# First-layer attention scores contracted in four 32-row groups, with one set of score banks

**Profiler page.** How to read it: one execution, slowest core, us unless ns; L and a number is a source line. 1 busy time by engine, 2 the same in 40 slices (tenths; PEclk the granted TensorE clock), 3 DMA queues, 4 the chain that set the end, 5 groups by cost and what they waited for, 6 DMA issues and landing times.

```text
span 1118.8 us, 24415 instructions
## 1 busy us (share of the span) xinstructions
PE 1007.5 (90%) x6840; PEld 891.8 (80%) x6841; DVE 641.7 (57%) x1874; ACT 461.0 (41%) x1088; POOL 310.0 (28%) x523
## 2 busy tenths in 40 slices
PE   4999999999999964999999999958999999929995
PEld 3788888888888854999999999837888888827774
DVE  2667777777777643333323333136899989745552
ACT  1344444444444412444454444413444434306663
POOL 3111212212221131222222223110133323235774
PEclk9999999999999956999999999979999999758998
DMA  6112211123111004110111101021122221032331
GB/s 189 51 51 77 93 59 59 59 70 102 64 59 50 11 24 113 39 33 30 38 34 38 33 29 32 5 78 34 50 68 68 68 65 59 20 91 80 101 104 37
DMA packets 57099, 66.10 MB, mean 59 GB/s; under 512 B 12894, under 2 KB 50903, under 8 KB 57056
## 3 DMA queue, kind: packets, MB, share of 16 engines
q1 hardware_dynamic: 48176, 46.77, 14.3%
q0 software_dynamic: 6816, 16.86, 4.2%
q10 hardware_dynamic: 2064, 1.98, 0.6%
HBM read 45.69 MB, written 21.72 MB: 60 GB/s over the span
## 4 chain that ended last, share of the span: by engine, by line
PE 71%; DVE 14%; issue 7%; POOL 2%; ACT 2%; DMA 1%; DVEq 1%; ACTq 1%; SPq 0%; POOLq 0%
PE ps L947 16%; PE ps L958 15%; PE ps L778 10%; PE ps L755 7%; PE ps L724 5%; PE ps L764 4%; PE ps L736 2%; DVE scratch L1062 2%; PE ps L797 2%; PE ps L739 2%; DVE scratch L1058 2%; DVE scratch L1034 2%; PE ps L822 2%; PE ps L933 1%; PE ps L810 1%
## 5 line engine op out<-in xcount | busy, mean ns | idle before, releaser
L947 PEld LDWEIGHTS ps<-scratch 128*128 128x128 f32 x1560 | 186.4, 195 | 17.3 <-issue 8.2
L947 PE MATMUL ps<-scratch 128*128 128x128 f32 x1560 | 193.3, 280 | 3.9 <-ACT scratch L663 3.0
L778 PEld LDWEIGHTS ps<-scratch 77*128 77x128 f32 x1536 | 189.0, 197 | 6.0 <-DVE scratch L1076 1.6
L778 PE MATMUL ps<-scratch 77*128 77x17 f32 (+1 forms) x1536 | 185.1, 267 | 1.0 <-DVE scratch L1076 0.5
L958 PE MATMUL ps<-w2sb,scratch 128*128 x780 | 185.0, 384 | 0.5 <-ACT scratch L671 0.5
L958 PEld LDWEIGHTS ps<-w2sb,scratch 128*128 128x128 f32 x780 | 142.2, 190 | 22.6 <-issue 1.8
L671 ACT ACTIVATE scratch<-ps,b1T 128x128 f32<-128x128 f32 x390 | 109.4, 379 | 115.7 <-PE ps L958 115.5
L420 POOL TENSOR_TENSOR scratch<-scratch,eps 128x1 f32<-128x1 f32 (+1 forms) x142 | 26.6, 187 | 415.9 <-DVE scratch L1014 143.2
L755 PE MATMUL ps<-scratch 128*128 128x308 f32 x384 | 124.9, 450 | 8.4 <-DVE scratch L1034 6.0
L552 ACT ACTIVATE scratch<-ps 77x512 f32<-77x512 f32 x192 | 103.5, 589 | 48.8 <-PE ps L764 47.7
L1318 DVE TENSOR_SCALAR scratch<-scratch 128x256 f32<-128x256 f32 x78 | 32.3, 414 | 152.2 <-PE ps L933 139.4
(11 more groups left out here) (141 smaller groups left out, 1301.5 us busy)
## 6 DMA issues: line engine op xcount, KB each, us to landing
scratch<-slot_rows SPq DMA_DIRECT2D x78, 129.0 KB, 2.1
w1sb<-in_L_ffn_w_dram SPq DMA_DIRECT2D x16, 512.0 KB, 4.4
w2sb<-in_L_ffn_w_dram SPq DMA_DIRECT2D x16, 512.0 KB, 5.2
xres<-in_x_dram SPq DMA_DIRECT2D x16, 256.0 KB, 5.0
xres<-x_between_layers SPq DMA_DIRECT2D x16, 256.0 KB, 2.7
scratch<-in_ctx_dram SPq DMA_DIRECT2D x32, 77.0 KB
w1sb<-in_L_ffn_W_dram SPq DMA_DIRECT2D x16, 128.0 KB, 2.1
w2sb<-in_L_ffn_W_dram SPq DMA_DIRECT2D x16, 128.0 KB, 2.1
```

The costliest lines, as they stand in the source:

```text
L778: ins = pe.matmul(ps[:, 6, h * (d + 1):(h + 1) * (d + 1)], pt_sb[g][:, k, :], vaug[:, h * (d + 1):(h + 1) * (d + 1)], start=True, stop=True)
L947: ins = pe.matmul(ps[:, 2 * r + n // 4, (n % 4) * P:(n % 4 + 1) * P], w1_tile[:, k, n * P:(n + 1) * P], f_xT[:, k, :], start=(k == 0), sto ...
```

**Old kernel.**

| | before |
|---|---|
| median of three executions | 1123.42 us |
| the three executions | 1117.48, 1124.66, 1123.42 us |
| span of the profiled execution | 1118.8 us |
| busy in the span: TensorE, its weight loads | 1007.5 us (90%), 891.8 us (80%) |
| busy in the span: VectorE, ScalarE, GpSimd | 641.7 us (57%), 461.0 us (41%), 310.0 us (28%) |
| mean granted TensorE clock | 0.943 of full speed |
| TensorE busy from 60 to 430 us, in the first layer's attention | 345.47 us of 370 us, clock 0.95 |
| chain that ended last, by engine | TensorE 71%, VectorE 14%, issue 7% |

**Reference program.**

```python
qry = (attend_from @ w_q + b_q).reshape(B, S, H, d)      # H = 16, d = 16
kv = attend_to @ w_kv + b_kv
key, val = jnp.split(kv, 2, axis=-1)                     # Z = 77 rows, 16 heads
logits = jnp.einsum('bshd,bzhd->bhsz', qry, key)
logits = logits - jnp.triu(jnp.ones((S, Z))) * MASK_VAL
attn = jax.nn.softmax(logits, axis=-1)
out = jnp.einsum('bhsz,bzhd->bshd', attn, val).reshape(B, S, F)
return out @ w_out + b_out
```

**Patch.** Each tile's scores of all 16 heads are made by one call, `score_tile`. It goes over the two feature blocks and four groups of 32 rows; each product contracts the 32 rows of two heads and gives 2 x 77 columns, and group g writes bank g. `kbd` shrinks to two heads' columns in each block, with a mask that splits each 32 rows into two halves. Both units of a tile now read four banks that the next tile's scores overwrite. The second layer keeps its scheme. In TensorE's order `score_tile(b, 1)` stands after the transposes of unit 1 and the routing, and `score_tile(b + 1, 0)` after the transposes of unit 3. In VectorE's order unit 2 moves behind the next batch's normalised input and the residual. ScalarE's order is not changed. The heads of a unit are other ones than before.

```diff
@@ -129,6 +129,7 @@
         tg = sb("tg", [P, 4])
         ident = sb("ident", [P, P])
         headmask = {0: sb("headmask0", [P, 8]), 1: sb("headmask1", [P, 4])}
+        half_of, pair_of = sb("half_of", [P, 4]), sb("pair_of", [P, 2])
         maskneg = sb("maskneg", [P, TPB, Z])
         wr = sb("wr", [P, NC, E])
         brb = sb("brb", [P, E])
@@ -168,7 +169,7 @@
         (xhat, xT, ctxs, cT, qT, kbd, vaug, vnext, p0, p1, pt0, pt1, attn, attnT, xst, mv, veps, rstd, mx, rinv,
 
          r_x, r_st, r_mv, r_veps, r_rstd, lg, is_top, slot_of, tmax, tmax2, slot_f
-         ) = carve([P, TPB, D], [P, NC, S], [Z, D], [P, NC, Z], [P, NC, S], [P, NC, 8 * Z], [Z, 16 * 17], [Z, 16 * 17],
+         ) = carve([P, TPB, D], [P, NC, S], [Z, D], [P, NC, Z], [P, NC, S], [P, NC, HG * Z], [Z, 16 * 17], [Z, 16 * 17],
                    [P, 2, GZ], [P, 2, GZ], [Z, HG, P], [Z, HG, P], [P, D], [P, NC, P],
                    [P, TPB, 6], [P, TPB, 2], [P, TPB], [P, TPB], [P, 2 * HG], [P, 16],
                    [P, TPB, D], [P, TPB, 6], [P, TPB, 2], [P, TPB], [P, TPB], [P, TPB, E], [P, TPB, E], [P, TPB, E],
@@ -399,6 +400,8 @@
                                         fill=0.0, base=0, channel_multiplier=1))
                 link(pool.affine_select(headmask[L][:], headmask[L][:], pattern=[[d, n]], compare_op=ALU.is_ge,
                                         fill=0.0, base=d - 1, channel_multiplier=-1))
+            link(pool.tensor_tensor(half_of[:], headmask[0][:, 0:4], headmask[0][:, 4:8], ALU.add))
+            link(pool.tensor_tensor(pair_of[:], half_of[:, 0:2], half_of[:, 2:4], ALU.add))
 
             pool.affine_select(maskneg[:, 0, :], maskneg[:, 0, :], pattern=[[-1, Z]], compare_op=ALU.is_gt,
                                fill=-ATT[0]["mask_val"], base=0, channel_multiplier=1).then_inc(const_made, 1)
@@ -745,15 +748,25 @@
                         pe.wait_ge(A["kbd_done", L], b + 1)
                         pe.wait_ge(A["q_sb", L], b + 1)
                     wait(pe, A["sub_done", L], n - 1)
-                    if L == 0 and u == 1:
-                        wait(pe, R["lg_done", L], b - 2)
                     for g in range(2):
-                        if L == 0:
-                            lhs, rhs = qT[:, u % 2, (u // 2) * P:(u // 2 + 1) * P], kbd[:, u % 2, g * GZ:(g + 1) * GZ]
-                        else:
-                            lhs, rhs = qT[:, g, u * P:(u + 1) * P], kbd[:, g, 0:GZ]
+                        lhs, rhs = qT[:, g, u * P:(u + 1) * P], kbd[:, g, 0:GZ]
                         ins = pe.matmul(ps[:, 2 * buf + g, 0:GZ], lhs, rhs, start=True, stop=True)
                     ins.then_inc(A["s_ps", L], 1)
+
+                def score_tile(b, j):
+
+                    if j == 0:
+                        pe.wait_ge(A["kbd_done", 0], b + 1)
+                        pe.wait_ge(A["q_sb", 0], b + 1)
+                    wait(pe, A["sub_done", 0], U * b + 2 * j)
+                    if j == 0:
+                        wait(pe, R["lg_done", 0], b - 2)
+                    for c in range(NC):
+                        for g in range(4):
+                            rows = slice(32 * g, 32 * g + 32)
+                            ins = pe.matmul(ps[:, g, c * 2 * Z:(c + 1) * 2 * Z], qT[rows, c, j * P:(j + 1) * P],
+                                            kbd[rows, c, 0:2 * Z], start=True, stop=True)
+                    ins.then_inc(A["s_ps", 0], 2)
 
                 def turn_p(b, u):
                     n = U * b + u
@@ -774,7 +787,7 @@
                     for g in range(2):
                         pe.wait_ge(A["pt_sb", L], 2 * n + g + 1)
                         for k in range(HG):
-                            h = (u % 2) * 8 + g * HG + k if L == 0 else g * HG + k
+                            h = (k // 2) * 8 + (2 * (u % 2) + g) * 2 + k % 2 if L == 0 else g * HG + k
                             ins = pe.matmul(ps[:, 6, h * (d + 1):(h + 1) * (d + 1)], pt_sb[g][:, k, :],
                                             vaug[:, h * (d + 1):(h + 1) * (d + 1)], start=True, stop=True)
                     ins.then_inc(A["av_ps", L], 1)
@@ -837,8 +850,11 @@
                 project_kv(0)
                 turn_x(0)
                 project_q(0)
-                scores(0, 0)
-                scores(0, 1)
+                if L == 0:
+                    score_tile(0, 0)
+                else:
+                    scores(0, 0)
+                    scores(0, 1)
                 pe.wait_ge(bias_loaded, 16 * 4 * (L + 1))
                 for n in range(HIDDEN[L] // P):
                     ins = pe.transpose(ps[:, 6, n * E:(n + 1) * E], b1_rows[L][:, n * P:(n + 1) * P], ident[0:E, 0:E])
@@ -854,7 +870,6 @@
                 def batch0(b, _r, _m):
                     nxt, past = before(b, NB - 1), not isinstance(b, int) or b > 0
                     turn_p(b, 0)
-                    scores(b, 2)
                     if past:
                         turn_attn(b - 1, 1)
                     weigh_v(b, 0)
@@ -863,9 +878,9 @@
                     turn_p(b, 1)
                     if since(b, 2):
                         route(b - 2)
+                    score_tile(b, 1)
                     if nxt:
                         turn_x(b + 1)
-                    scores(b, 3)
                     if nxt:
                         turn_ctx(b + 1)
                     weigh_v(b, 1)
@@ -875,12 +890,10 @@
                     if nxt:
                         project_kv(b + 1)
                     weigh_v(b, 2)
-                    if nxt:
-                        scores(b + 1, 0)
                     turn_attn(b, 0)
                     turn_p(b, 3)
                     if nxt:
-                        scores(b + 1, 1)
+                        score_tile(b + 1, 0)
                     project_out(b, 0)
                     weigh_v(b, 3)
                     if past:
@@ -997,7 +1010,7 @@
                 prep = Chain(dve, A["prep_chain", L], wait_carried)
                 sm_chain, norm_chain = Chain(dve, A["sm_chain", L]), Chain(dve, norm_link)
                 sm_links = (2, 2, 1, 1) if L == 0 else (2, 2)
-                hm = headmask[L]
+                hm = pair_of if L == 0 else headmask[1]
 
                 def row(t):
                     return xres[:, bass.ds(t, 1), 0:D].rearrange("p a d -> p (a d)")
@@ -1030,11 +1043,12 @@
 
                     dve.wait_ge(A["kv_ps", L], b + 1)
                     wait(dve, A["s_ps", L], U * b)
+                    n = 2 if L == 0 else hpc
                     for c in range(NC):
                         ins = dve.scalar_tensor_tensor(
-                            out=kbd[:, c, 0:hpc * Z].rearrange("p (h z) -> p h z", h=hpc),
-                            in0=ps[:, 7, c * Z:(c + 1) * Z].unsqueeze(1).broadcast_to([P, hpc, Z]), scalar=bk[:, c:c + 1],
-                            in1=hm[:].unsqueeze(2).broadcast_to([P, hpc, Z]), op0=ALU.add, op1=ALU.mult)
+                            out=kbd[:, c, 0:n * Z].rearrange("p (h z) -> p h z", h=n),
+                            in0=ps[:, 7, c * Z:(c + 1) * Z].unsqueeze(1).broadcast_to([P, n, Z]), scalar=bk[:, c:c + 1],
+                            in1=hm[:].unsqueeze(2).broadcast_to([P, n, Z]), op0=ALU.add, op1=ALU.mult)
                     ins.then_inc(A["kbd_done", L], 1)
 
                 def make_v(b):
@@ -1204,11 +1218,11 @@
                 def batch0(b, _r, _m):
                     nxt, past = before(b, NB - 1), not isinstance(b, int) or b > 0
                     softmax_unit(b, 1)
-                    softmax_unit(b, 2)
                     if nxt:
                         prep_apply(b + 1)
                     if past:
                         residual(b - 1, 1)
+                    softmax_unit(b, 2)
                     softmax_unit(b, 3)
                     normalise(b, 0)
                     if past:
```

**Effect.** The kernel now needs 13.4% more time.

The changed kernel takes 1267.72 us, against 1122.82 us for the kernel before: 1.134 times the time (95% interval 1.130 to 1.137), or 145 us more. The forecast was 66 us more.

The account below looks back on a forecast made before the run. TensorE was taken to set the time in the first layer's attention, about 23.6 us a batch. Two waits less cheaper scores, 4.0 + 1.9 - 1.8 = 4.1 us, times 16 about 66 us slower, gave 1190 us, range 1160 to 1225.

Parts of the forecast that it names:

- The first wait: First layer's attention, ahead of the context transposes: TensorE idles some 4.0 us a batch behind ScalarE's unchanged order.
- The second wait: At the batch's end, ahead of the row transposes: TensorE waits another 1.9 us, mostly for a VectorE chain.
- The scores' own price: First layer's score products: a sixteen-product call takes 1.6 us, between 0.6 and 2.5; TensorE's work falls 1.8 us a batch.
- the sum: First layer's attention: 4.0 + 1.9 - 1.8 = 4.1 us a batch, times 16 about 66 us slower.

**Why the prediction was wrong.**

The prediction said: slower, 1190 us, through two new waits of TensorE; measured were 1267.72 us against 1122.82 us before. The direction and both waits were right, and the range ended 43 us too low.

The main cause of the loss is the order that came with the single set of score banks. It makes TensorE wait 5.5 us a batch, and in the first layer's attention TensorE's clock fell from 1.00 to 0.76 with it. With that order and one set of banks, but the old 128-row products, the kernel took 1325.8 us at best; with the 32-row products alone, in the old order, 1139.3 us.

**The first wait.** The prediction put 4.0 us ahead of the context transposes, since the scores of unit 2 now start a chain through VectorE and four ScalarE operations on which these transposes depend. Measured: 3.6 us. With ScalarE's order alone changed, so that its copies of unit 1 and of the next input came ahead of the exponent of unit 2, that wait went from 46.0 to 10.1 us in thirteen of the sixteen batches. The mechanism is shown.

**The second wait.** It put 1.9 us ahead of the row transposes, behind VectorE's chain from the next batch's first scores. Measured: 2.0 us.

**The scores' own price.** It put a call of 16 heads at 1.6 us, as an estimate between 0.6 and 2.5 us. Measured: 0.73 us from its start to the next line, where two calls of eight heads took 2 x 1.05 = 2.1 us. (The prediction counted 2.5 us for these two, from the lengths of records that overlap with the next line.) So this term was mis-sized, and the change was better in it than forecast: about 2.7 us saved a batch, by these starts, instead of 1.8. The Trainium skill, on its page "TensorEngine Tiling (Array Packing)", section "Theoretical Speedup", gives a speedup of up to 4 where a dimension is 32 or less. This trace shows 2.1 / 0.73 = 2.9, for float32 products 154 columns wide.

**The step that failed: the sum had no term for the clock.** It took 4.0 + 1.9 - 1.8 = 4.1 us a batch and let all other work run as long as before, when the clock of the attention was 1.00. But the clock of the thirteen batches fell to 0.76. Behind the waits the same lines ran at about half speed: behind the first the query projection took 3.76 us instead of 1.97 and the weighting 3.17 instead of 1.86, behind the second the row transposes 1.11 instead of 0.66. With twelve wide products a batch placed in the two waits, whose output nothing reads, and no order or dependency changed, the clock was 0.98 and the kernel took 1189.3 us, 1267.7 - 1189.3 = 78 us less. So the low clock cost about 78 us. (No run placed such products away from the waits; that it is the waits being filled, and not TensorE having more to do, that brought the clock back is likely but not shown.) What is left over the kernel before, 1189.3 - 1120.6 = 69 us (the kernel before as run beside it), is the waits, now filled, less the shorter scores, for which the sum had 66 us. That these two agree so closely is in part luck: the scores were cheaper than in the sum, and some batches of that run kept a slow stretch.

In thirteen inner batches TensorE is idle 67.8 us more in the changed kernel (72.3 us less 4.5 us before) and busy 353.1 - 300.4 = 52.7 us longer; together that is the 120.5 us by which the stretch is longer. With the waits filled its own products took 276.9 us, so the 52.7 us split into 76 us of low clock less 23.5 us of work saved at a clock of 0.98 (300.4 - 276.9). These 23.5 us are 1.8 us a batch; this is less than the 2.7 us above, and part of the gap is the slow stretches that were left in that run.

The Trainium skill's page "TensorE: Matmul & The Clock Gate", section "What's actually happening", says that the array's clock is halved when it has been idle and full when it has been busy. The trace agrees for the stretches behind the two waits; that the clock also fell without a wait, with the 32-row products in the old order, shows that waiting isn't needed for it. How long such a stretch lasts stays open: with the first wait almost gone, by ScalarE's order, the clock of the attention fell further, from 0.76 to 0.71.

**What to carry to other kernels.**

When a change opens waits on a TensorE that had hardly any, allow for the work behind them to run at half speed, besides the waits themselves; here the low clock cost about 78 us, and the waits less the savings 69 us. A cheaper product is worth little if its place in the order puts a chain of other engines into the gap: follow the fixed order of steps of every engine that was not reordered, here ScalarE's. To separate the two costs, try wide products in the waits, with all dependencies left alone.

**What was not expected of the hardware.**

- Adding TensorE work made the kernel faster. Twelve float32 products a batch, of 128 rows by 240 columns, 5.3 us of TensorE time (69.1 us in thirteen batches), took it from 1267.7 to 1189.3 us.
- Twice the products took no longer on twice the row groups: eight float32 products of 32 rows by 154 columns on four row groups (16 records) and four on two row groups (8 records) both took 0.73 us to the next line.
- The clock fell with no wait ahead: with the 32-row products in the old order TensorE was busy for 309.64 of 312.35 us, and the clock was 0.92, against 1.00 with the wider products.
- Ten transposes of the identity with float32 data took 1.25 us, and placed in a wait of 3.6 us they closed only 1.1 us of it.
